# First attention of a two-layer tower: the normalising product moved to GpSimd, two PSUM copies moved to ScalarE, the turned sums one place later on TensorE

### Which function is being tuned?

```python
Q, K, V = (proj(W_Q), proj(W_K), proj(W_V))          # (B, 16, 512, 16)
Q = _apply_rope(Q, cos, sin)
K = _apply_rope(K, cos, sin)
scores = jnp.einsum('bhsd,bhtd->bhst', Q, K) / jnp.sqrt(jnp.float32(D_K))
scores = jnp.where(causal[None, None], scores, -jnp.inf)
attn = jax.nn.softmax(scores, axis=-1)
out = jnp.einsum('bhst,bhtd->bhsd', attn, V)
```

### What does the change do?

The copy of the turned maxima's upper part goes from VectorE to ScalarE, and the subtraction stays on VectorE but comes after the maximum of n = 2 instead of n = 1. The turned sums are now copied from PSUM to `values` by ScalarE, sums of exponentials included; VectorE takes the reciprocal from that copy at n = 0 of the next step, and GpSimd multiplies in place at the start of that step, ahead of the first triangle. TensorE turns the sums at n = 4 instead of n = 3. PSUM bank `psM` is released by ScalarE's copy.

```diff
--- before.py
+++ after.py
@@ -1426,7 +1426,7 @@
         rec = k.sb("rec", [P, 2, TG, HG])
         psS = k.ps("psS", [P, RING, 2, 512])
         psO, psM = k.ps("psO", [P, 512]), k.ps("psM", [P, 512])
-        s = {n: k.sem(n) for n in "scoresA max topT_ps topT scoresB exp pv outT turned rec norm zero".split()}
+        s = {n: k.sem(n) for n in "scoresA max topT_ps topT scoresB exp pv outT turned plain rec norm zero".split()}
         s_m_out, s_m_in = ([k.sem(f"{name}{n}") for n in range(2)] for name in ("m_out", "m_in"))
         upper, lower, sp_load, sp_store, sp_stored, n_pieces = split
         block = ctx.enter_context(nc.Block())
@@ -1439,22 +1439,32 @@
                 pool.affine_select(out=own, in_=own, compare_op=ALU.is_ge, fill=0.0, base=0, pattern=[[0, HG], [1, P]],
                                    channel_multiplier=-1).then_inc(s["zero"], 1)
 
+            def normalise(w):
+                b, hg = divmod(w, NHG)
+                out = va[:, b * TG:(b + 1) * TG, 0:DK, HG * hg:HG * (hg + 1)]
+                pool.wait_ge(s["rec"], w + 1)
+                pool.tensor_tensor(out, out, rec[:, w % 2].unsqueeze(2).to_broadcast([P, TG, DK, HG]), ALU.mult
+                                   ).then_inc(s["norm"], 1)
+
             for at in range(pairs.EARLY, LOADED):
                 pairs.minus_rows(pool, at)
-            for u in range(NU + 3):
-                if u >= 3:
+            for u in range(NU + 5):
+                if u >= 5:
+                    normalise(u - 5)
+                if 3 <= u < NU + 3:
                     triangle(u - 3, 0)
                 if u < n_pieces:
                     upper(pool, u)
-                if u >= 3:
+                if 3 <= u < NU + 3:
                     triangle(u - 3, 1)
                     triangle(u - 3, 2)
                 if u < n_pieces:
                     lower(pool, u)
                 if 0 <= u - n_pieces - 3 < len(next_weights.ws):
                     next_weights.pool_split(pool, u - n_pieces - 3)
-                if u >= 3:
+                if 3 <= u < NU + 3:
                     triangle(u - 3, 3)
+            pool.wait_ge(s["norm"], NU)
 
         @block.sync
         def _(sp):
@@ -1541,7 +1551,7 @@
             def turn_top(v):
                 pe.wait_ge(s["max"], 6 * v + 6)
                 if v >= 4:
-                    pe.wait_ge(s["norm"], v - 3)
+                    pe.wait_ge(s["plain"], v - 3)
                 pe.transpose(psM[0:HG * TG, 0:P], top[:, v % 2].rearrange("p h t -> p (h t)"), ident[:]
                              ).then_inc(s["topT_ps"], 1)
 
@@ -1549,7 +1559,7 @@
                 pe.wait_ge(s["outT"], w + 1)
                 pe.wait_ge(s["topT"], MROWS * min(w + 3, NU - 1) + MROWS)
                 if w >= 1:
-                    pe.wait_ge(s["norm"], w)
+                    pe.wait_ge(s["plain"], w)
                 for i in range(TG):
                     mm = pe.transpose(psM[:, P * i:P * (i + 1)], outT[:, w % 2, P * i:P * (i + 1)], ident[:])
                 mm.then_inc(s["turned"], 1)
@@ -1583,7 +1593,7 @@
                         key_scores(u - 3, n)
                     if n == 1 and 0 <= u - 1 < NU:
                         turn_top(u - 1)
-                    if n == 3 and 0 <= u - 4 < NU:
+                    if n == 4 and 0 <= u - 4 < NU:
                         turn_out(u - 4)
 
         @block.scalar
@@ -1611,10 +1621,26 @@
                     act.wait_ge(s["turned"], w - 1)
                 act.copy(outT[:, w % 2, :], psO[:]).then_inc(s["outT"], 1)
 
+            def high_top(v):
+                act.wait_ge(s["topT_ps"], v + 1)
+                if v >= 2:
+                    act.wait_ge(s_m_out[v % 2], 16 * (v // 2))
+                act.copy(topT[:, v % 2, 0, :], psM[0:HG * TG, 0:P]).then_inc(s["topT"], 1)
+
+            def take_turned(w):
+                b, hg = divmod(w, NHG)
+                act.wait_ge(s["turned"], w + 1)
+                act.copy(va[:, b * TG:(b + 1) * TG, :, HG * hg:HG * (hg + 1)].rearrange("p t d h -> p t h d"),
+                         psM[:].rearrange("p (t h c) -> p t h c", h=HG, c=VW)[:, :, :, 0:DK + 1]).then_inc(s["plain"], 1)
+
             for u in range(NU + 4):
                 for n in range(6):
                     if 0 <= u - 3 < NU:
                         exps(u - 3, n)
+                    if n == 1 and 0 <= u - 1 < NU:
+                        high_top(u - 1)
+                    if n == 4 and 0 <= u - 4 < NU:
+                        take_turned(u - 4)
                     if n == 1 and 0 <= u - 4 < NU:
                         take_out(u - 4)
 
@@ -1634,32 +1660,26 @@
                     src, dst = psS[:, bank, :, 0:cols], top[:, u % 2, n % 2:HG:2, i]
                 dve.tensor_reduce(dst, src, AX.X, ALU.max).then_inc(s["max"], 1)
 
-            def top_rows(v):
-                dve.wait_ge(s["topT_ps"], v + 1)
-                if v >= 2:
-                    dve.wait_ge(s_m_out[v % 2], 16 * (v // 2))
-                dve.tensor_copy(topT[:, v % 2, 0, :], psM[0:HG * TG, 0:P]).then_inc(s["topT"], 1)
+            def low_top(v):
                 dve.wait_ge(s["topT"], MROWS * v + 1)
                 dve.tensor_tensor(topT[:, v % 2, 1, :], psM[0:HG * TG, 0:P], topT[:, v % 2, 0, :].bitcast(F32),
                                   ALU.subtract).then_inc(s["topT"], 1)
 
-            def normalise(w):
+            def over_sums(w):
                 b, hg = divmod(w, NHG)
-                dve.wait_ge(s["turned"], w + 1)
-                out = psM[:].rearrange("p (t h c) -> p t h c", h=HG, c=VW)
-                dve.reciprocal(rec[:, w % 2], out[:, :, :, DK]).then_inc(s["rec"], 1)
-                dve.wait_ge(s["rec"], w + 1)
-                dve.tensor_tensor(va[:, b * TG:(b + 1) * TG, 0:DK, HG * hg:HG * (hg + 1)].rearrange("p t d h -> p t h d"), out[:, :, :, 0:DK],
-                                  rec[:, w % 2].unsqueeze(3).to_broadcast([P, TG, HG, DK]), ALU.mult).then_inc(s["norm"], 1)
-
-            for u in range(NU + 4):
+                dve.wait_ge(s["plain"], w + 1)
+                if w >= 2:
+                    dve.wait_ge(s["norm"], w - 1)
+                dve.reciprocal(rec[:, w % 2], va[:, b * TG:(b + 1) * TG, DK, HG * hg:HG * (hg + 1)]).then_inc(s["rec"], 1)
+
+            for u in range(NU + 5):
                 for n in range(6):
                     if u < NU:
                         maxima(u, n)
-                    if n == 1 and 0 <= u - 1 < NU:
-                        top_rows(u - 1)
-                    if n == 3 and 0 <= u - 4 < NU:
-                        normalise(u - 4)
+                    if n == 0 and 0 <= u - 5 < NU:
+                        over_sums(u - 5)
+                    if n == 2 and 0 <= u - 1 < NU:
+                        low_top(u - 1)
 
 
 def out_ffn_sq(nc, a, res, va, bands, next_weights, ident, rstd, shift):
```

### What did one profiled run look like?

How to read it: one execution, slowest core, us unless ns; L and a number is a source line. 1 busy time by engine, 2 the same in 40 slices (tenths; PEclk the granted TensorE clock), 3 DMA queues, 4 the chain that set the end, 5 groups by cost and what they waited for, 6 DMA issues and landing times. The chain is left out here.

```text
span 1410.2 us, 29370 instructions
## 1 busy us (share of the span) xinstructions
PE 1220.7 (87%) x9695; PEld 959.7 (68%) x9696; DVE 848.0 (60%) x1794; ACT 649.7 (46%) x1253; POOL 665.5 (47%) x616
## 2 busy tenths in 40 slices
PE   6886999999978948880899785999959999999996
PEld 3664555555546837670577574999948888888885
DVE  5997788888827957996555395644413333333332
ACT  3881666666665544430354464333213334334342
POOL 7865677777352221877300000277014555555553
PEclk9995899999999978785899998999979999999998
DMA  2587999999500004654445231011167335555331
GB/s 56 174 258 254 263 265 278 282 286 274 126 3 2 1 28 146 197 172 119 105 105 113 82 105 45 16 31 31 51 201 226 53 57 142 138 139 140 52 54 19
DMA packets 123811, 179.28 MB, mean 127 GB/s; under 512 B 27124, under 2 KB 84764, under 8 KB 123716
## 3 DMA queue, kind: packets, MB, share of 16 engines
q1 hardware_dynamic: 106820, 159.62, 39.3%
q0 software_dynamic: 16896, 18.44, 7.7%
HBM read 104.73 MB, written 74.31 MB: 127 GB/s over the span
## 5 line engine op out<-in xcount | busy, mean ns | idle before, releaser
L1635 DVE TENSOR_REDUCE att_top<-att_psS 128x4 f32<-128x512 f32 (+2 forms) x192 | 195.0, 1037 | 46.1 <-PE att_psS L1522 43.6
L2840 POOL DMA_INDIRECT out<-ffn1c_y,ffn_table x72 | 113.3, 1574 | 174.4 <-DMA out<-ffn1c_y,ffn_table 89.2
L2973 DVE TENSOR_TENSOR ffn1c_hid<-ffn1c_psG,ffn1c_sil 128x512 f32<-128x512 f32 x72 | 49.8, 692 | 142.5 <-PE ffn1c_psG L2878 142.5
L1606 ACT ACTIVATE att_prob<-att_psS 128x1024 f32<-128x1024 f32 (+1 forms) x96 | 83.3, 888 | 64.2 <-PE att_psS L1536 64.2
L1516 PE MATMUL att_psS<-pairs_ka,pairs_qa 48*128 48x384 f32 (+3 forms) x512 | 100.2, 400 | 12.8 <-DMA pairs_ka<-k_parts 7.7
L2878 PE MATMUL ffn1c_psG<-ffn1c_w_h,ffn1c_xh 128*128 x288 | 96.9, 418 | 12.2 <-DMA ffn1c_w_l<-experts_lo 9.9
L1606 ACT ACTIVATE pairs_part<-att_psS 128x1024 f32<-128x1024 f32 (+1 forms) x96 | 82.9, 888 | 35.8 <-PE att_psS L1536 35.8
L2589 POOL DMA_INDIRECT ffn_rows<-normed_rows,ffn_table x72 | 71.1, 987 | 58.7 <-DVE ffn_gate L2463 30.9
L1536 PE MATMUL att_psS<-pairs_qa,pairs_ka 50*128 50x256 f32 (+3 forms) x512 | 88.9, 389 | 2.6 <-DVE att_top L1635 0.8
L2878 PE MATMUL ffn1c_psG<-ffn1c_w_h,ffn1c_xl 128*128 x288 | 90.3, 395 | 0.0
L2878 PE MATMUL ffn1c_psG<-ffn1c_w_l,ffn1c_xh 128*128 x288 | 90.2, 395 | 0.0
(11 more groups left out here) (397 smaller groups left out, 3490.0 us busy)
## 6 DMA issues: line engine op xcount, KB each, us to landing
prep_raw<-in_w_all SPq DMA_DIRECT2D x27, 512.0 KB, 5.6
experts_hi<-ffn0w_room SPq DMA_DIRECT2D x27, 512.0 KB, 5.9
experts_lo<-prep_lo SPq DMA_DIRECT2D x27, 512.0 KB, 7.4
ffn1c_w_h<-experts_hi SPq DMA_DIRECT2D x24, 512.0 KB, 3.7
ffn1c_w_l<-experts_lo SPq DMA_DIRECT2D x24, 512.0 KB, 4.7
qkv_near<-near_keys SPq DMA_DIRECT2D x32, 320.0 KB, 4.3
q_parts<-pairs_part SPq DMA_DIRECT2D x8, 1024.0 KB, 4.1
k_parts<-pairs_part SPq DMA_DIRECT2D x16, 512.0 KB, 5.9
```

Of the source, the lines that this page charges most:

```text
L1606: act.activation(dst, src, ACT.Exp, scale=0.25).then_inc(s["exp"], 1)
L1635: dve.tensor_reduce(dst, src, AX.X, ALU.max).then_inc(s["max"], 1)
L2840: pool.indirect_dma_start(out=rows_out, in_=y[:, t.buf, :], in_offset=None, out_offset=bass.IndirectOffsetOnAxis(ap=table[:, t.value:t.val ...
L2973: dve.tensor_tensor(hid[:, t.par, :], psG[:, t.par, 1, :], sil[:, t.par, :], ALU.mult).then_inc(s["act"], 1)
```

### How long did it take before?

| | |
|---|---|
| median of 3 runs | 1415.29 us (1413.41 to 1416.00) |
| the profiled execution | 1411.94 us, span 1410.2 us |
| mean granted TensorE clock | 0.931 |
| busy over the whole span | TensorE 1220.7, VectorE 848.0, ScalarE 649.7, GpSimd 665.5 us |
| first attention | about 118 to 416 us of the span |
| normalising product on VectorE, 128x256 | x32, 0.608 us each |
| reciprocal on VectorE, 128x16 | x32, 0.258 us each |
| turned maxima on VectorE, 16x128: copy, subtraction | x32 each, 0.268 and 0.278 us each |
| turned sums on TensorE, four 128x128 a unit | about 0.66 us a unit |
| ScalarE's copy of the sums, 128x512 | 0.586 us each |
| DMA share, 190 to 330 us and 365 to 400 us | 1.00 to 1.06, and 0.26 |

### What did the forecast say?

The prediction took TensorE to set the pace (busy 33.71 of 35 us) and summed 1415.3 + 5.5 (steps) - 2 (DMA) + 0.7 (end) to about 1419.3 us. It predicted 1419.0 us, range 1410.0 to 1424.0.

### Faster or slower?

Change in run time: +0.75%.

The changed kernel takes 1424.12 us (median of 10 runs, 1422.23 to 1429.20); the kernel before, in runs beside it, takes 1412.79 us (median of 10). The ratio is 1.0075, 95% interval 1.0057 to 1.0093: slower by 8 to 13 us. The profiled execution took 1421.37 us, its span is 1419.7 us against 1410.2. So the two profiles lie 9.5 us apart and the two medians 11.3 us: what the traces account for is the 9.5 us.

A forecast was written before the change was run, and what follows sets the result against it.

The forecast's parts named there:

- ScalarE's new copies: In the steps: the ScalarE copies, like the GpSimd product, were claimed to fit into idle time in between.
- The forecast start of the query scores of n = 4: On TensorE: at 380.33, after ScalarE's first exponential of n = 2 ends at about 380.25 and some 0.07 us of signalling.
- The same work from there on: After the query scores of n = 4 start: same work from 380.33 instead of 380.11, losing about 0.2 us a step.
- What DMA swallows: Steps that a DMA holds up: they swallow perhaps 2 us of the 5.5 us lost over some 28 steps.
- VectorE's relief: Before the key scores of n = 3: without VectorE's copy they could start about 0.2 us sooner.
- The forecast's rival: Exponentials of n = 2 do not bind, TensorE gains 0.28 us a step, time 1409 us; "faster" was given 0.27.
- The end of the stage: Last unit's copy on ScalarE and product on GpSimd (0.74 us for 256 elements): about 0.7 us more.

### Why was the prediction right in its direction and short in its size?

A step here is one pass of the pipeline, one unit further. The forecast was 1419.0 us, 3.7 us above the 1415.3 us from which it counted. Measured were 1424.12 us, 0.1 us above the top of the stated range, against 1412.79 us, a ratio of 1.0075 (1.0057 to 1.0093): a loss of 8 to 13 us where 3.7 were forecast. (The forecast's own terms, 1415.3 + 5.5 - 2 + 0.7, add up to 1419.5, not to the 1419.3 it states; nothing hangs on that.)

**The main cause is the place of the turned sums on TensorE:** standing one place later, they leave the next query scores to wait for ScalarE's exponential, and a step takes 8.89 us instead of 8.48. With the change complete but the turn put back at n = 3 the kernel took 1416.11 us, ratio 1.0019 (0.9995 to 1.0043), and an undisturbed step 8.15 us instead of 8.89. With only the turn moved in the kernel before it took 1421.16 us, ratio 1.0052, and a step of 8.89 us, the changed kernel's to the hundredth. So the moved copies and the moved product do not lengthen the step; they cost 0.9 us at the end of the stage (below). Whether they are also behind the rest of the 3 us between 1424.12 and 1421.16 us is not shown, as the intervals of the two ratios overlap.

**Why that place matters: right.** The ring has three double banks, so the query scores of n = 4 need the bank of the key scores of n = 2. The turn uses another bank, and it ran while ScalarE finished reading that one. Without it TensorE's matmuls idle 0.51 us. The forecast took it that ScalarE's new copies fit into its idle time, and they do: the pair of exponentials starts 1.94 us after the query scores of n = 2 in both kernels (379.46 less 377.52, 386.11 less 384.17). The forecast start of the query scores of n = 4, 0.22 us behind the place where the turn used to start, is what the trace shows (2.81 against 2.59 us after the query scores of n = 2). When in the changed kernel ScalarE's copy of the sums was put behind that exponential instead of ahead of it, and nothing else was changed, the idle time went from 0.51 to 0.37 us and the step from 8.89 to 8.79.

In the changed kernel ScalarE's copy of the sums (0.58 us) stands ahead of that exponential in every step, and only its move in the program brought the 0.10 us. The Trainium skill, *Perfetto Trace Analysis*, section "Tensor Engine Instruction (MATMUL, LD_WEIGHTS)", says that ScalarE, VectorE and GpSimd are strict first-in first-out and that TensorE alone reorders, by pulling weight loads ahead; the traces here agree with it for ScalarE.

**"The same work from there on": the step that failed.** The prediction took the stretch from the turn to the value products (query scores, key scores, turn, query scores) as 1.80 us in either order. It took 1.99 us after the change (4.80 less 2.81). So the step lost 0.41 us, not 0.2. About 0.10 of the missing 0.19 us lies in the query scores of n = 5, which now stand right behind the turn. The step of the kernel before, with the weight loads and the matmuls' starts:

```profile
377.52 0.45 PE L1516 MATMUL att_psS<-pairs_ka,pairs_qa 48*128 48x384 f32 x2
...
380.70 0.19 PEld L1516 LDWEIGHTS att_psS<-pairs_ka,pairs_qa 48*128 48x128 f32 x2 [0.17 <-issue]
...
381.03 0.29 PE L1522 MATMUL att_psS<-m_later,m_half 64*128 64x128 bf16 x4
381.13 0.48 PE L1536 MATMUL att_psS<-pairs_qa,pairs_ka 50*128 50x256 f32 x4
...
381.33 0.19 PEld L1516 LDWEIGHTS att_psS<-pairs_ka,pairs_qa 48*128 48x128 f32 x2
...
381.45 0.40 PE L1516 MATMUL att_psS<-pairs_ka,pairs_qa 48*128 48x512 f32 x2
381.69 0.29 PE L1522 MATMUL att_psS<-m_later,m_half 64*128 64x128 bf16 x4
...
381.91 1.74 PE L1566 MATMUL att_psO<-pairs_part,values 128*32 128x512 f32 x16
```

There the load for n = 5 (381.33) runs 0.12 us ahead of its matmul (381.45), and the mask's matmuls follow 0.24 us behind. In the changed kernel load and matmul start together behind the turn, at 388.41, and the mask's follow after 0.34 us. The query scores of n = 4 had that cost before, behind the turn (0.33 us, 380.70 to 381.03); now they have it behind the idle time, so it is paid twice. The other 0.09 us lie between the key scores of n = 4 and what follows them: 0.41 us to the turn, where it was 0.32 us to the next query scores. Why the load isn't ahead there was not tried by itself.

The Trainium skill, *TensorE: Matmul & The Clock Gate*, in "The mechanism" of its part on packing small matmuls, says that TensorE pulls a weight load ahead of running matmuls when it goes to another row group or to the background weight buffer. The trace is in line with it: the turn's matmuls take all 128 rows, and the load right behind them isn't ahead, while the key scores run in pairs, one on rows 0 to 49 and one on rows 64 to 113, and behind them the load, which begins with rows 0 to 47, is 0.12 us ahead. No run here changes the rows alone, so this reason isn't shown.

**What DMA swallows: right in kind, too small.** The forecast let steps that a DMA holds up swallow 2 us of the loss. Above the undisturbed length the kernel before spends 4.3 us in 27 steps (8.64 against 8.48 us each), the changed kernel 0.5: 3.8 us swallowed. So 27 x 0.41 = 11.1 us less 3.8 is 7.3 us in those steps. With the whole change but the turn back at n = 3 it worked the other way: 27 x 0.33 = 8.9 us were won, 13.6 instead of 4.3 us lost, and nothing was left. With a quarter of the expert stores that kernel took 1402.64 us against 1409.20 us of the kernel before with the same stores, and its steps are 8.18 us in the mean. So TensorE set the pace only in part: over the first 24 of the 27 steps, in which expert pieces are moved, the full stores hold the mean of a step at 8.66 us in the kernel before and 8.72 us with the turn back, though the engines could do it in 8.48 and 8.15.

**VectorE's relief: right, and worth nothing here.** The forecast had the key scores of n = 3 start 0.2 us sooner; they start 0.33 us sooner (1.88 instead of 2.21 us after the query scores of n = 2). With the turn at n = 3 it shortens a step by 0.33 us (8.48 to 8.15), close to the 0.28 us that the waits of the kernel before show. With the turn at n = 4 the step is 8.89 us with the relief and without it. The forecast's rival, that the exponential would not bind and 1409 us result, is refuted by the 0.51 us of idle matmuls.

**The end of the stage: nearly right.** The last unit's way through ScalarE and GpSimd was forecast to cost 0.7 us. From the last turn to the first matmul of the next stage were 1.89 us before (414.20 to 416.09); now the chain goes through three engines and two more signals, in the timeline of the changed kernel:

```profile
421.74 0.66 PE L1564 MATMUL att_psM<-m_ident,att_outT 128*128 128x128 f32 x4 [0.70 <-ACT att_outT L1622]
422.43 0.61 ACT L1633 COPY values<-att_psM 128x272 f32<-128x272 f32 x1 [0.74 <-PE att_psM L1564]
423.07 0.25 DVE L1673 RECIPROCAL att_rec<-values 128x16 f32<-128x16 f32 x1 [4.17 <-ACT values L1633]
423.41 0.62 POOL L1446 TENSOR_TENSOR values<-values,att_rec 128x256 f32<-128x256 f32 x1 [2.30 <-DVE att_rec L1673]
...
424.54 1.73 PE L1738 MATMUL ffn0a_psA<-m_ident,values 128*128 128x128 f32 x7 [2.15 <-PEq L1419]
```

That is 2.80 us, 0.91 more, where 0.7 was forecast. The next stage starts 8.4 us later than before (424.54 against 416.09), which is most of the 9.5 us between the two profiled spans; the rest lies in stages that the change does not touch. The medians lie 11.3 us apart; the 2 us by which that is more than the profiles are not explained.

### What carries over to other kernels?

An instruction that needs no bank of the ring, standing between two that do, may be what hides the time for which a bank is still being read. Before it is moved, work out for the instruction behind it when its own bank comes free; a wait that the profile of before doesn't show can be there the moment the filler has gone. Relief on an engine off the critical path, and the move of a filler, should be two edits: here the first alone shortens the undisturbed step by 0.33 us, and the second alone costs 0.41 us (with both, a step is 0.41 us longer too). And where DMA is near its limit in a stage, ask what length of step it allows before counting a gain of the engines: here a gain of 8.9 us in the engines gave 0 until the stores were cut.

### What was not expected of the hardware?

- Query scores of the same shape cost 0.10 us more when they stand behind the turn or behind idle time (mask matmuls 0.34 instead of 0.24 us after the first start), so the order of the same matmuls changes their sum.
- GpSimd's product of 128x256 from SBUF took 0.62 us, as long as VectorE's from PSUM did (0.61 us); ScalarE's copy of 128x272 with short strided runs took 0.63 us, more than its plain copy of 128x512 (0.59 us).
- The DMA share of the stretch from 190 to 330 us was 1.04 at 275 GB/s in the kernel before and 1.02 at 274 GB/s in the changed kernel with the turn back at n = 3, so the engines' 0.33 us brought no more bytes a second.
